# Two grouped convolutions with pre-normalisation: a column-sum row moved by one transfer, other places in the order, and a shift ahead of a buffer wait

### Which function is being tuned?

```python
# x: (32, 384, 56, 56) f32. _gn: group norm, 32 groups of 12 channels, no affine part
def _L0_conv_ref(x, pe, weight, bias):        # depthwise, circular along H (56 taps)
    xp = x + pe
    x_cat = jnp.concatenate([xp, xp[:, :, :H - 1, :]], axis=2)
    out = lax.conv_general_dilated(x_cat, weight, window_strides=(1, 1), padding='VALID', feature_group_count=C, ...)
    return out + bias[None, :, None, None]

def _L1_conv_ref(x, k):                       # depthwise 3x3, padding 1
    return lax.conv_general_dilated(x, k, window_strides=(1, 1), padding=((1, 1), (1, 1)), feature_group_count=C, ...)

x = x + _L0_conv_ref(_gn(x), L0_conv_pe, L0_conv_weight, L0_conv_bias)
x = x + _L1_conv_ref(_gn(x), L1_conv_k)
```

### What does the change do?

The two column-sum transfers become one with 24 rows, and its semaphore is awaited at 16 a unit. VectorE reduces the column sums in step 5, not 3. From the second group on, the four constant-row transfers are issued behind the store and the reload of part 3, not of part 1, so behind the column sums. GpSimd computes the shift before it waits for the XN buffer, not behind that wait, and ScalarE, which was held by the shift, now waits for the buffer itself.

```diff
--- before.py
+++ after.py
@@ -149,6 +149,13 @@
         def normalised(l, u):
             return XN[norm_place[l, u] % NXN]
 
+        def wait_buffer(engine, l, u):
+            place = norm_place[l, u]
+            if place >= NXN:
+                m, w = norm_order[place - NXN]
+                for s in range(2):
+                    engine.wait_ge((conv0_done if m == 0 else conv1_done)[s], CG * (w + 1))
+
         @block.sync
         def _(sp):
             def load_x(u, p):
@@ -190,10 +197,8 @@
                 sp.wait_ge(x1_done, ADDS * (u + 1))
                 if u >= 1:
                     sp.wait_ge(gain_summed, u)
-                for s in range(2):
-                    row = s * SIDE + ONE
-                    sp.dma_start(GAIN[s * CG:(s + 1) * CG].rearrange("c b v -> c (b v)"),
-                                 X[u % NX][row:row + 1].rearrange("p c b v -> p c (b v)")).then_inc(gain_moved, 16)
+                sp.dma_start(GAIN[:].rearrange("c b v -> c (b v)"),
+                             X[u % NX][ONE:SIDE + ONE + 1:SIDE].rearrange("p c b v -> p c (b v)")).then_inc(gain_moved, 16)
 
             for p in range(PARTS):
                 load_x(0, p)
@@ -220,7 +225,7 @@
                     reload(PARTS * u + p - RELOAD_LAG)
                     if u % 2 == 1 and p == 3 and (u + 5) // 2 < NGROUP:
                         reload_w0((u + 5) // 2)
-                    if u % 2 == 0 and p == 1 and u // 2 + 2 < NGROUP:
+                    if u % 2 == 0 and p == 3 and u // 2 + 2 < NGROUP:
                         place_rows(u // 2 + 2)
                 if u % 2 == 1 and u // 2 + 2 < NGROUP:
                     for s in range(2):
@@ -247,7 +252,7 @@
                     last.then_inc(dve_stats, 1)
 
             def sum_gain(u):
-                dve.wait_ge(gain_moved, 32 * (u + 1))
+                dve.wait_ge(gain_moved, 16 * (u + 1))
                 if u >= 3:
                     for s in range(2):
                         dve.wait_ge(sums_done[1][s], u - 2)
@@ -311,7 +316,7 @@
                         add_conv0(n)
                     if i == 0 and exists(v + 1):
                         statistics(v + 1, 2)
-                    if i == 3 and exists(v - 1):
+                    if i == 5 and exists(v - 1):
                         sum_gain(v - 1)
                     if i == 7 and rows_group(v - 1) is not None:
                         sum_w0(rows_group(v - 1))
@@ -517,6 +522,7 @@
 
             def normalise(l, u):
                 act.wait_ge(shift_ready[l], u + 1)
+                wait_buffer(act, l, u)
                 for b in range(POOL_IMAGES, NB):
                     last = nc.scalar.activation(normalised(l, u)[:, :, b, :], X[u % NX][:, :, b, :], ACT.Identity,
                                                 bias=SHIFT[l][u % 2][:, b - POOL_IMAGES:b - POOL_IMAGES + 1],
@@ -581,16 +587,12 @@
                 nc.gpsimd.memset(GAINS[k][:], 1.0).then_inc(gains_filled, 1)
 
             def normalise(l, u):
-                place = norm_place[l, u]
-                if place >= NXN:
-                    m, w = norm_order[place - NXN]
-                    for s in range(2):
-                        pool.wait_ge((conv0_done if m == 0 else conv1_done)[s], CG * (w + 1))
                 if u >= 2:
                     pool.wait_ge(xn_act[l], u - 1)
                 pool.wait_ge(scale_ready[l], u + 1)
                 nc.gpsimd.tensor_tensor(SHIFT[l][u % 2][:], NEG[l][u % 2][:, POOL_IMAGES:], SCALE[l][u % 2][:, POOL_IMAGES:],
                                         ALU.mult).then_inc(shift_ready[l], 1)
+                wait_buffer(pool, l, u)
                 for b in range(POOL_IMAGES):
                     last = nc.gpsimd.tensor_scalar(normalised(l, u)[:, :, b, :], X[u % NX][:, :, b, :],
                                                    NEG[l][u % 2][:, b:b + 1], SCALE[l][u % 2][:, b:b + 1],
```

### What does the profiler show before the change?

One profiled execution on the slowest core, in us unless ns is written; L12 is line 12 of the kernel. 1 busy time (PEld: TensorE's weight loads), 2 busy tenths in 40 slices (PEclk: granted clock), 3 DMA queues, 4 the chain that ended last, 5 costly groups with the idle time before them and its releaser, 6 DMA issues.

```text
span 1367.5 us, 41984 instructions
## 1 busy us (share of the span) xinstructions
PE 1283.9 (94%) x14848; PEld 719.1 (53%) x14848; DVE 1131.1 (83%) x1892; ACT 1175.9 (86%) x4770; POOL 1103.6 (81%) x1929
## 2 busy tenths in 40 slices
PE   0789999999999999999999999999999999999998
PEld 0245555555555555555554555555555555555555
DVE  3678988888988888898888898888889888888853
ACT  5699998999999989899898999999989989999750
POOL 2489888888988888888888898888888888889842
PEclk9999999999999999999999999999999999999999
DMA  9439988998998888898898899899889889988543
GB/s 379 190 98 313 328 313 309 313 313 296 332 307 316 313 311 299 311 334 303 310 315 308 292 329 324 302 314 316 306 303 337 302 307 312 316 305 305 194 152 149
DMA packets 124769, 402.48 MB, mean 294 GB/s; under 512 B 16528, under 2 KB 18064, under 8 KB 124560
## 3 DMA queue, kind: packets, MB, share of 16 engines
q1 hardware_dynamic: 124464, 399.79, 83.5%
q10 hardware_dynamic: 96, 0.01, 0.0%
HBM read 220.65 MB, written 176.16 MB: 290 GB/s over the span
## 4 chain that ended last, share of the span: by engine, by line
PE 64%; SPq 8%; DVE 7%; DMA 7%; issue 6%; ACT 4%; POOL 3%; ACTq 1%; DVEq 0%; POOLq 0%
PE conv L350 18%; PE conv L342 16%; PE conv L358 15%; PE conv L371 14%; DMA GAIN<-X 6%; SPq L186 6%; POOL XN L595 3%; DVE X L296 3%; DVE X L287 2%; SPq L195 2%; ACT XN L521 2%; DVE GAINS L254 1%; ACT ROWS L531 1%; DVE SCALE L279 1%; POOL SHIFT L592 1%
## 5 line engine op out<-in xcount | busy, mean ns | idle before, releaser
L595 POOL TENSOR_SCALAR XN<-X,NEG,SCALE 128x336 f32<-128x336 f32 x1792 | 1080.6, 621 | 0.2 <-issue 0.2
L342 PE MATMUL conv<-XN,W 64*56 64x448 f32 x3072 | 720.6, 540 | 35.8 <-DVE X L296 33.9
L350 PE MATMUL conv<-XN,W 64*56 64x448 f32 x3072 | 746.5, 541 | 0.1
L371 PE MATMUL conv<-XN,W 64*57 64x448 f32 x3072 | 724.7, 544 | 21.5 <-POOL XN L595 18.7
L358 PE MATMUL conv<-XN,W 64*56 64x432 f32 x3072 | 718.5, 528 | 0.0
L296 DVE TENSOR_TENSOR X<-conv,X 128x896 f32<-128x896 f32 x384 | 417.3, 1087 | 94.2 <-PE conv L358 93.6
L488 ACT ACTIVATE SKIP<-X 128x336 bf16<-128x336 f32 x1024 | 477.8, 469 | 3.0 <-issue 3.0
L287 DVE TENSOR_TENSOR X<-conv,X 128x896 f32<-128x896 f32 (+1 forms) x512 | 427.5, 835 | 17.8 <-PE conv L371 17.6
L358 PEld LDWEIGHTS conv<-XN,W 64*56 64x56 f32 x3072 | 237.5, 126 | 101.7 <-issue 54.7
L371 PEld LDWEIGHTS conv<-XN,W 64*57 64x57 f32 x3072 | 200.9, 128 | 165.2 <-issue 104.5
L350 PEld LDWEIGHTS conv<-XN,W 64*56 64x56 f32 x3072 | 220.4, 126 | 97.5 <-PE conv L342 27.5
(11 more groups left out here) (40 smaller groups left out, 552.9 us busy)
## 6 DMA issues: line engine op xcount, KB each, us to landing
X<-x SPq DMA_DIRECT2D x384, 448.0 KB, 6.0
out<-X SPq DMA_DIRECT2D x384, 448.0 KB, 4.6
W<-w SPq DMA_DIRECT2D x32, 1008.0 KB, 8.8
W<-w SPq DMA_DIRECT2D x32, 348.0 KB, 6.4
GAIN<-X SPq DMA_DIRECT2D x128, 21.0 KB
W<-ROWS SPq DMA_DIRECT2D x120, 1.3 KB
W<-ROWS ACTq DMA_DIRECT2D x8, 1.3 KB
MARKS<-marks SPq DMA_DIRECT2D x1, 57.5 KB, 6.5
```

Source lines behind the costliest of these rows:

```text
L342: nc.tensor.matmul(conv1[q // 2 % 2][LIVE[s], q % 2, 0:N], W1[u // 2 % 2][PART[s], c, 1, :], normalised(1, u)[PART[s], c].rearrange("p b v ...
L350: nc.tensor.matmul(conv1[q // 2 % 2][LIVE[s], q % 2, 0:N], W1[u // 2 % 2][PART[1 - s], c, 2 - 2 * s, :], normalised(1, u)[PART[1 - s], c]. ...
L371: nc.tensor.matmul(conv0[WIDE[s], n % 3, 0:N], W0[u // 2 % 2][PART[s], c, 0:OUT], normalised(0, u)[PART[s], c].rearrange("p b v -> p (b v) ...
L595: last = nc.gpsimd.tensor_scalar(normalised(l, u)[:, :, b, :], X[u % NX][:, :, b, :], NEG[l][u % 2][:, b:b + 1], SCALE[l][u % 2][:, b:b + ...
```

### How long did it take before?

| what | value |
|---|---|
| median of 3 runs | 1370.98 us (1370.5 to 1371.47) |
| profiled execution | 1369.57 us, span 1367.5 us |
| TensorE (PE) busy | 1283.9 us, 94% |
| ScalarE (ACT) busy | 1175.9 us, 86% |
| VectorE (DVE) busy | 1131.1 us, 83% |
| GpSimd (POOL) busy | 1103.6 us, 81% |
| mean traffic | 294 GB/s |
| mean granted clock of TensorE | 0.998 |

### What happened to the run time?

The kernel now needs 3.3% less time.

The changed kernel takes 1326.24 us (median of 4 runs, 1324.68 to 1326.78) against 1370.9 us before: a ratio of 0.9672 (95% interval 0.9657 to 0.9686), 44.7 us saved.

The account below looks back on a forecast made before the run. The prediction took TensorE to bound the kernel in steady state. Its terms summed as 1371 - 34 - 3 - 1 + 3 = 1336 us, put at 1338 us for ScalarE's little room, range 1328 to 1358.

Parts of the forecast that it names:

- TensorE bounds the kernel: In steady state TensorE is busy 39.55 us of a 40.6 us pair of phases; VectorE, ScalarE and GpSimd have idle time.
- The column-sum wait vanishes: Column sums land near 617, their VectorE sum runs near 620, so TensorE's idle before L342 goes: minus 33.9 us.
- The ragged restart: TensorE matmuls resume a little unevenly after each stall; removing this saves an estimated 0.1 us a pair, another 3 us.
- constant rows landing just too late: Constant rows land near 624 to 625; VectorE waits up to 1 us before their sum, costing 0 to 5 us, 3 counted.
- ScalarE having little room: With the pair falling to 39.4 us, ScalarE's 37.07 busy us leave little room: 1338 us said instead of 1336.
- GpSimd's shift ahead of the buffer wait: Takes 0.2 to 0.3 us from each of 60 GpSimd starts; GpSimd has slack, so 0 to 3 us, 1 counted.
- One transfer instead of two: On the sync queue, one column-sum issue (0.74 us) instead of two, within a transfer issued about 3 us earlier.
- The other side: VectorE stands 3 us before the constant-row sum, TensorE loses over 1 us a pair, stores lose more: 1375 us; slower 0.07.

### Why the direction was right and the size too small

**The main cause.** The kernel before lost its 44.7 us because VectorE stood in line for the column sums: 78.5 us of waiting, about 2.5 us in every pair of phases. Their two transfers were issued behind four transfers of constant rows that need not have gone first. Moving nothing but the VectorE sum two steps later brought 1369.7 us down to 1326.1 us and left no such wait, and moving nothing but the four constant-row transfers behind the column sums brought it to 1327.7 us; the full change took 1326.2 us. That the wait acts by holding back residual adds, and with them the conv banks in PSUM, is read in the trace: VectorE's sum ran at 620.84 us, its add at 621.65, and TensorE's next matmul started at 622.88 behind 1.05 us of idle time.

**TensorE bounds the kernel: right.** After the change TensorE is busy for all of 800.00 us in the middle of the run (160 to 960 us), against 777.29 us of 800 before, at a granted clock of 1.00 in both. The stretch of 40.6 us that the forecast took for a pair of phases was a little long; a pair takes 40.17 us before.

**The column-sum wait vanishes, and with it 33.9 us of TensorE idle time: right.** No such wait is left after, and the idle time behind the add is gone. Measured from the constant-row matmuls of the same pair, the column sums go out 4.4 us earlier and are reduced 4.0 us after the point at which VectorE used to begin waiting; the forecast had about 3 us for each. The forecast took the idle time on TensorE, not the 78.5 us on VectorE, and this was the better choice. Across kernels that shortened the wait by different amounts, the loss per pair was the wait less about 1 us: 2.53 us of waiting cost 1.44 us, 1.93 us cost 0.88 and 0.95 us cost 0.05. So about the first microsecond is bridged; that it is bridged by work for which TensorE already has free banks is a reading of the code and was not measured by itself. VectorE still waits after the change, 70.8 us in all for ScalarE, and TensorE loses nothing by it. The rule held for waits of 1 to 2.5 us a pair only: with the sum two steps too early the wait was 137.7 us and the loss against the kernel after 178 us.

**The ragged restart, 0.1 us a pair or 3 us: the term that was mis-sized, and the step that failed.** The forecast let matmuls resume a little unevenly after each stall and put 3 us on it, a size for which it gave no row. It measured 0.34 us a pair, 11 us over 31 pairs. One pair fell from 40.17 to 38.78 us; of these 1.39 us the trace had shown only 1.05 as idle. The rest was inside TensorE's busy time, 39.12 us a pair before and 38.78 after, for the same matmuls. Around the stall 28 matmuls started in 4 us where the kernel after starts 46. Whole runs say the same within a few us: TensorE's busy time fell by 13.7 us, or by 10 us against two other kernels without the stall (1273.7 and 1273.8 us busy, with the sum moved alone and with all but the shift). With the two column-sum transfers merged and nothing else changed, the idle time behind the add was 15.2 us while the kernel lost 27.4 us against the kernel after, so again some 12 us in 30 stalls were hidden, though each stall was only half as long. In these two kernels it came with each stall and did not shrink with its length. The trace shows how it hides: in full flow four matmuls start about every 0.37 us, each shown 0.54 us long, so they overlap. When the stream breaks, the tail of the last ones (four matmuls alone for 0.92 us, from 620.91 us) and the slow start of the next count as busy although fewer are started.

**Two costs that did not come.** The forecast charged 3 us for constant rows landing just too late, and 2 us for ScalarE having little room. The last of the four transfers was issued by 603.0 us and the sum that reads them ran at 607.54 without a wait; in the whole run there is none before it. ScalarE went from 36.65 us busy in 40.17 to 36.56 in 38.78. VectorE does wait for it more often than before (70.8 us in 64 waits, against 25.2 in 30), but these waits are bridged, and TensorE is busy without a break in the middle of the run. These 5 us and the 8 us missed on the restart, less the 1 us booked for GpSimd's shift, account for the 12 us between 1338 and 1326 us. The Trainium skill (DMA: Bandwidth & Descriptors, "Rules for kernel authors") advises issuing a DMA early and waiting on its semaphore late, so that its fixed cost is hidden. This case agrees: in the kernel before the last column-sum transfer landed 2.76 us after the start of its issue, and in the kernel after 9.6 us of other work lie between its issue at 594.22 us and its use at 603.80, which hides such a landing.

**GpSimd's shift ahead of the buffer wait, 0 to 3 us: right, and not told from zero.** With it alone the kernel took 1367.7 us against 1369.7 (ratio 0.9991, interval 0.9979 to 1.0003), and the full change without it took 1325.1 us. In the middle of the run (160 to 960 us) TensorE did not wait for GpSimd's images even once, before or after, so an earlier start of GpSimd had nothing to shorten there.

**One transfer instead of two: counted by the forecast only as part of the earlier landing, and right.** Alone it took the kernel from 1370.0 to 1353.6 us: with one issue less ahead of the landing, the wait fell from 78.5 to 59.7 us. Once the sum or the order was moved it added nothing that was measured: the sum moved alone is already at 1326.1 us.

**The other side, 1375 us if the constant rows came 3 us too late: did not happen.** They had 4.5 us between the end of their issue and their use.

### What carries over to other kernels?

Look in an in-order queue for a small transfer that a busy engine needs soon, sitting behind ones that nobody needs yet; either swap them or move the consumer later, since one of the two is enough. Measure what a wait costs at the engine that bounds the kernel, in work started per microsecond between two equal points of the pipeline: the idle time that the trace prints there was too low here, by about 0.4 us a stall, because the matmuls overlap. Expect a wait to be free up to what the buffers bridge (here about 1 us a pair), and its cost to follow it nearly one for one above that, up to the 2.5 us a pair seen here. Longer waits can cost more than their length: in the kernel with the sum two steps too early they did, and TensorE's clock fell as well.

### What did the runs show of the hardware?

Idle time on TensorE can cost a second time. In the kernel that summed two steps too early TensorE stood idle 3.42 us before 636.83 us, and the granted clock was 0.50, that is 1.2 instead of 2.4 GHz, from 637 to 639 us, 0.64 in the next microsecond and 1.00 after it; in these stretches it started 8, 8, 12 and 16 matmuls a microsecond. The mean granted clock of that run was 0.958. For the same 14848 matmuls TensorE was busy 1343.4 us in it, against 1283.9 us in the kernel before. The stall of 1.05 us in the kernel before drew no such drop: the clock reads 1.00 in the stretch from 620.50 to 624.50 us that holds it, and in the next ones. The Trainium skill (TensorE: Matmul & The Clock Gate, "Part 1: The HAM clock gate") says that the clock is passed at full or half rate by how busy TensorE has recently been; the two levels in these rows agree with it.
